# Row stacks of the last two head groups: copies on SyncE's queue in place of selector products

**Profile.** The page is one execution under the profiler, slowest core; times in us unless marked ns, Lnnn a source line. Parts: engine busy times, 40 slices in busy tenths (PEclk is TensorE's granted clock), DMA queues, the critical chain, the costliest instruction groups (busy, mean ns, idle before and its releaser), DMA issues. The chain is left out here.

```text
span 271.7 us, 4266 instructions; the slowest of 8 cores (269.9 to 271.7 us)
## 1 busy us (share of the span) xinstructions
PE 234.0 (86%) x1459; PEld 189.2 (70%) x1459; DVE 187.4 (69%) x376; ACT 159.1 (59%) x313; POOL 146.8 (54%) x174
## 2 busy tenths in 40 slices
PE   7959179997669989689899899988999799999991
PEld 7848047675546667557668545466999799999990
DVE  3946999799737899987647523365437966777753
ACT  5683195722563786675545898846596175566521
POOL 5262508977630877656693254483772456687102
PEclk9997757999799999799999999999999869889998
DMA  6896000000000000000079920000006544460001
GB/s 158 254 348 235 0 1 0 4 0 0 0 4 1 1 0 0 0 4 0 0 177 326 320 111 0 2 0 2 2 0 168 149 148 109 154 204 2 0 2 39
DMA packets 3333, 19.88 MB, mean 73 GB/s; under 512 B 1008, under 2 KB 1264, under 8 KB 2032
## 3 DMA queue, kind: packets, MB, share of 16 engines
q1 hardware_dynamic: 3312, 19.61, 23.7%
HBM read 19.34 MB, written 0.26 MB: 72 GB/s over the span
## 5 line engine op out<-in xcount | busy, mean ns | idle before, releaser
L86 PE MATMUL ffn_bank<-ffn_xT_hi,all_w_lo 128*128 128x256 f32 (+2 forms) x136 | 40.8, 300 | 0.0
L320 POOL TENSOR_TENSOR all_w_lo<-all_w,third_w_hi 128x512 fp32r<-128x512 f32 x16 | 22.4, 1432 | 14.9 <-ACT third_w_hi L316 14.9
L320 POOL TENSOR_TENSOR all_w_lo<-all_w,ffn_w_hi 128x512 fp32r<-128x512 f32 x16 | 22.0, 1408 | 14.5 <-ACT ffn_w_hi L316 14.5
L86 PEld LDWEIGHTS ffn_bank<-ffn_xT_hi,all_w_lo 128*128 128x128 f32 (+1 forms) x136 | 27.2, 200 | 0.5
L437 ACT ACTIVATE ffn_h_hi<-ffn_h 128x512 fp32r<-128x512 f32 x16 | 10.1, 632 | 28.5 <-DVE ffn_h L519 28.5
L1299 POOL TENSOR_TENSOR ffn_h_lo<-ffn_h,ffn_h_hi 128x512 fp32r<-128x512 f32 x14 | 19.0, 1354 | 8.8 <-ACT ffn_h_hi L1353 8.7
L84 PE MATMUL ffn_bank<-ffn_xT_hi,ffn_w_hi 128*128 128x256 f32 x64 | 19.5, 305 | 1.7 <-DVE ffn_h L519 1.7
L891 POOL TENSOR_TENSOR attn_at<-attn_at,attn_tri 128x256 f32<-128x256 f32 (+1 forms) x12 | 10.9, 918 | 17.7 <-ACT attn_at L951 17.7
L522 DVE TENSOR_TENSOR ffn_h_lo<-ffn_h,ffn_h_hi 128x512 fp32r<-128x512 f32 x16 | 11.7, 734 | 11.2 <-ACT ffn_h_hi L437 11.2
L85 PE MATMUL ffn_bank<-ffn_xT_lo,ffn_w_hi 128*128 128x256 f32 x64 | 19.3, 302 | 0.0
L84 PE MATMUL ffn_bank<-ffn_xT_hi,third_w_hi 128*128 128x256 f32 x64 | 18.2, 285 | 0.7 <-DVE ffn_xT_lo L250 0.7
(11 more groups left out here) (373 smaller groups left out, 789.3 us busy)
## 6 DMA issues: line engine op xcount, KB each, us to landing
all_w<-w SPq DMA_DIRECT2D x8, 1536.0 KB, 9.3
all_w<-w SPq DMA_DIRECT2D x1, 3216.0 KB, 19.2
attn_staged<-w SPq DMA_DIRECT2D x3, 512.0 KB, 8.7
all_w<-w SPq DMA_DIRECT2D x1, 1024.0 KB, 21.8
all_x<-x SPq DMA_DIRECT2D x2, 256.0 KB, 3.5
attn_staged<-w SPq DMA_DIRECT2D x1, 280.0 KB, 5.4
out<-all_x SPq DMA_DIRECT2D x2, 128.0 KB, 2.0
all_carry<-carry SPq DMA_DIRECT2D x1, 0.5 KB, 10.7
```

The costliest lines, as they stand in the source:

```text
L86: return pe.matmul(out, w_lo, x_hi, start=False, stop=stop, skip_group_check=True)
L320: return eng.tensor_tensor(self.lo[:, at, cols], self.staged[:, at, cols], self.hi[e % len(self.hi)][:, cols], ALU.subtract)
```

**Timings so far.**

| what | value |
|---|---|
| time, median of 3 runs (lowest to highest) | 272.92 us (272.56 to 273.17) |
| the profiled execution's own time | 273.48 us |
| its span, slowest of 8 cores (all: 269.9 to 271.7) | 271.7 us |
| TensorE busy | 234.0 us (86%) |
| VectorE / ScalarE / GpSimd busy | 187.4 / 159.1 / 146.8 us |
| the store of 128 KB at the end, from issue to landing | 2.0 us |
| score products of the attention stage, first to last | 152.9 to 174.7 us |

**Task.**

```python
q = _feature_map(q, gamma, beta)        # layer norm over the 16 features of a head
k = _feature_map(k, gamma, beta)
q = q * D ** (-0.5)
attn = jnp.einsum('bqhd,bkhd->bhqk', q, k) ** 2
attn = jnp.where(mask, attn, 0.0)       # lower triangle
o = jnp.einsum('bhqk,bkhd->bqhd', attn, v)
z = jnp.sum(attn, axis=-1)
o = o / (jnp.swapaxes(z, 1, 2)[..., None] + EPS)
return o.reshape(b, t, H * D) @ Wo.T
```

**Modification.** For groups 2 and 3, step "R" is left out of the list, so that no engine makes these stacks from selector products. Instead SyncE, having issued the loads of the next layer's weights, waits for the constants and the three `c_lo` blocks. It then issues 16 SBUF to SBUF copies for each pair of heads, 64 in all, of 16 rows each (1 KB a row into `stack_q`, 2 KB a row into `stack_k`). Ahead of group n it waits until the scores of group n - 2 are done. The first score product of each pair in these groups waits for all 16 copies of the pair.

```diff
@@ -698,6 +698,7 @@
 
 
 
+STACK_BY_DMA = 2
 AHEAD_PIECES = [(e, cols) for e in range(AHEAD4) for cols in UP_PIECES + DOWN_PIECES]
 ON_DVE = 2
 ON_POOL = len(AHEAD_PIECES) - ON_DVE
@@ -741,7 +742,7 @@
             for n in range(NG):
                 for i in range(NS):
                     yield "S", n, i
-                    if i < 4 and n + 1 < NG:
+                    if i < 4 and n + 1 < STACK_BY_DMA:
                         yield "R", n + 1, i
                     if n and i in P_AT:
                         yield "P", n - 1, P_AT.index(i)
@@ -795,6 +796,7 @@
         s_clo = c.sem("qk_lo")
         s_rf = c.sem("stack_full")
         s_stack = {"q": c.sem("q_stacked"), "k": c.sem("k_stacked")}
+        s_stacked = [c.sem(f"stacks_landed{i}") for i in range(PAIRS3 * STACK_BY_DMA, PAIRS3 * NG)]
         s_sc = c.sem("scores_full")
         s_at = c.sem("scores_squared")
         s_mask = c.sem("scores_masked")
@@ -850,10 +852,33 @@
 
             return slice(slot * P // 2, (slot + 1) * P // 2)
 
+        STACK_DMAS = 16
+
+        def stack_pair(sp, pair):
+
+            chunk, first = pair // 4, 2 * (pair % 4)
+            for head in range(2):
+                src = slice((first + head) * D3, (first + head + 1) * D3)
+                for r in range(REP):
+                    dst = slice((head * REP + r) * D3, (head * REP + r + 1) * D3)
+                    k_half, q_half = c_hi if r < 2 else c_lo, c_lo if r % 2 else c_hi
+                    n, i = pair // PAIRS3 % 2, pair % PAIRS3
+                    sp.dma_start(stack_q[dst, n, i, head, :].bitcast(F32),
+                                 q_half[src, 0, chunk * OWN:(chunk + 1) * OWN].bitcast(F32))\
+                      .then_inc(s_stacked[pair - PAIRS3 * STACK_BY_DMA], 16)
+                    sp.dma_start(stack_k[dst, n, i, :].bitcast(F32), k_half[src, 1 + chunk, :].bitcast(F32)).then_inc(s_stacked[pair - PAIRS3 * STACK_BY_DMA], 16)
+
         with nc.Block() as block:
             @block.sync
             def _(sp):
                 prefetch(sp)
+                sp.wait_ge(s_const, 20)
+                sp.wait_ge(s_clo, 3)
+                for n in range(STACK_BY_DMA, NG):
+                    if n >= 2:
+                        sp.wait_ge(s_sc, NS * (n - 1))
+                    for i in range(PAIRS3):
+                        stack_pair(sp, PAIRS3 * n + i)
 
             @block.gpsimd
             def _(pool):
@@ -1104,8 +1129,11 @@
                     if what == "S":
                         if part < PAIRS3:
 
-                            pe.wait_ge(s_stack["q"], 2 * (PAIRS3 * n + part + 1))
-                            pe.wait_ge(s_stack["k"], PAIRS3 * n + part + 1)
+                            if n < STACK_BY_DMA:
+                                pe.wait_ge(s_stack["q"], 2 * (PAIRS3 * n + part + 1))
+                                pe.wait_ge(s_stack["k"], PAIRS3 * n + part + 1)
+                            else:
+                                pe.wait_ge(s_stacked[PAIRS3 * (n - STACK_BY_DMA) + part], 16 * STACK_DMAS)
                         pair, j = SCORES[part]
                         m = NS * n + part
                         if m >= 3:
```

**Effect.** Slower: a run takes 12.5% more time than it did.

The kernel with the copies takes 307.17 us (median of 4, 306.68 to 307.35) against 272.92 us for the kernel before, run beside it: ratio 1.1254, 95% interval 1.1231 to 1.1276. It is slower by 34.25 us. The forecast was 290 us, with a range of 279 to 302.

The account below looks back on a forecast made before the run. TensorE was taken to pace the head groups, waiting for stacks whose 64 copies SyncE issues one after the other: 272.9 + 16 (shift of the end) + 1 (lower granted clock) = 290 us, range 279 to 302.

Parts of the forecast that it names:

- What bounds the stage: Attention head groups: TensorE sets the pace; without selector products groups 1 and 2 would win 1.35 us if stacks came on time.
- The copies come late and SyncE goes on without a pause: SyncE's 64 copies: first issue at about 157.4 us, no pause, last pair lands at 186.3 us, its product stood at 170.1.
- The price of an issue: SyncE's queue: 0.42 us taken per copy issue, so 64 issues are 26.9 us and the end moves by 16 us.
- The clock behind the wait: TensorE behind its waits for stacks: idle time of some microseconds lowers the granted clock, 1 us added.
- The two terms: Forecast sum: 16 us shift from 64 issues at 0.42 us each, and 1 us for a lower granted clock.
- The way to the other side: SyncE's issues priced by rows, 0.04 us per copy: all lands in time, kernel ends at 271.6 us; chance of faster 0.05.

**Why the direction was right and the time too low.**

**Main cause.** The changed kernel is slower by 34.25 us (307.17 against 272.92) because SyncE issues the 64 copies one after the other, at 0.63 us from one to the next, and TensorE has to wait for the last of them. The string runs from 158.3 to 200.1 us on the slowest core. The first score product of the last pair of heads, which needs the last 16 copies, starts at 201.5 us instead of 171.4. It is the number of copies that costs, not the bytes: with the same rows moved by 16 copies of 64 rows the kernel took 273.92 us, and with 32 copies, for the last group of heads alone, 292.0 us.

**What bounds the stage: right.** The forecast said that TensorE sets the pace of the head groups, and that leaving out the selector products would win 1.35 us if the stacks came on time. With neither products nor copies the kernel took 271.53 us against 273.22, a gain of 1.7 us (95% interval 0.9 to 2.5). Two small readings were off, and the forecast time does not use them: 16 selector products go, eight from each of two groups, and not eight in all; and 163.6 us is where the first pair of group 2 stood, while the second pair, of which the forecast spoke, stood at 164.2 us.

**The copies come late and SyncE goes on without a pause: right.** The first issue was expected at 157.4 us and came at 158.3. The last copy was expected 2 us behind the end of the string; it landed 2.0 us behind the start of its issue, 1.4 us behind the string's end.

**The price of an issue: this step failed.** The forecast took 0.42 us for each of the 64 issues, between the 0.38 us step behind a load of 8 KB and 0.58 us for one of 1.5 MB. Each copy took 0.59 us and the step was 0.63. With one long issue (1.1 to 1.7 us) and one gap of 0.4 us in the string of each of the eight cores, 64 issues cost 41.8 us on the slowest core in place of 26.9: 14.9 us too few, most of the 17 us by which the forecast fell short. Of the two prices that had been read, the value taken lay nearer the cheaper one, that of a small transfer. But size is not what the price of these copies goes by: rows of 1 KB and of 2 KB, 16 rows and 64 rows all cost 0.59 to 0.60 us. The range ended close above the dearer of the two prices (26 us of shift, so about 300 us), though the trace of the kernel before held dearer issues of small loads. On SyncE's queue (start, duration) stand 0.71 us for 0.5 KB and 0.74 and 1.33 us for 8 KB:

```profile
3.59 0.71 SPq L1740 DMA_DIRECT2D all_carry<-carry  x1
...
5.88 0.74 SPq L286 DMA_DIRECT2D all_route_bias<-bias  x1
...
78.78 1.33 SPq L648 DMA_DIRECT2D third_beta<-beta  x1
```

The Trainium skill, in "Perfetto Trace Analysis" under "What 'DMA-bound' means", names this case: a kernel can be bound on the issuing sequencer, whose track is then solid with DMA slices, and those slices are the making of descriptors, not the movement of data. The trace agrees as far as it shows this: SyncE's track is all but solid for 41.8 us, while the transfer engines are 0.16 to 0.17 busy in TensorE's waits. In "DMA: Bandwidth & Descriptors", under "Issuing engines are not separate DMA queues", the Trainium skill calls the time to initiate a transfer usually small relative to the transfer. Here it is not small: one copy takes 0.59 us to initiate and lands 2.0 us after its issue began, and as the copies land side by side while the issues stand in line, one pair's 16 copies take 10 us to initiate.

**The clock behind the wait: right in kind, too small.** 1 us was added for a lower granted clock; on the slowest core it is 3.7 us. From the end of the last wait to the output projection it takes 10.9 us at a granted clock of 0.56, where it took 7.2 us in the kernel before. With TensorE kept busy through that wait by 43 products that nobody reads, the same 77 products took 6.9 us at a clock of 1.00 on that core. Measured from the first transpose behind the wait, the stretch then took 6.52 to 6.54 us on all eight cores, against 7.70 to 10.26 us in the changed kernel. The kernel's time fell only to 305.51 us, and its trace shows these products holding the last score product back by about 1.8 us on the core with the longest span. So the 3.7 us are shown in the trace, and only in part in the time.

The two terms put right give 290 + 14.9 + 2.7 = 307.6 us, against 307.17 measured. That this comes so near is partly luck: the later first issue (0.9 us more), the earlier landing (0.6 us less) and the place where the last pair's score product stood in the kernel before, 171.4 us on this core and not 170.1 (1.3 us less), are not in this sum.

**The way to the other side** was an issue priced by its rows, 0.04 us for 16 rows. The runs refute it: 16 rows cost 0.59 us and 64 rows 0.60.

**What to carry to other kernels.**

Price a string of copies by the number of issues on one queue times the step from one to the next, with a range as wide as the issues in the whole trace, and set that against the time until the data are wanted; here the 16 copies of one pair of heads needed 10 us where a group of two pairs is worked off in 5 to 5.5. Small pieces that a matrix product gathers in one pass can be dear as separate copies, so count the copies before the bytes: 64 copies cost 34 us here, and 16 copies of the same bytes 0.7 us (0 to 1.3). Where a wait of some microseconds is put ahead of TensorE's work, add the lower clock behind it too, here up to 3.7 us. Whether sharing the copies between the queues of two engines would have saved the time was not tried.

**What the runs showed that was not expected.**

An issue took SyncE 0.59 us for 16 rows of 1 KB, 0.59 us for 16 rows of 2 KB and 0.60 us for 64 rows, but 0.33 us for the router's load of 8 KB from HBM and 0.74 and 1.33 us for two other loads of 8 KB. What makes the difference was not tried. Nor is it known what the one issue of 1.1 to 1.7 us is: it is the 9th of the 64 on four cores and the 37th or 38th on the other four. The gap of 0.4 us stands between the 48th and the 49th copy on all eight cores. With copies for the last group alone, 32 in all, neither appears on any core; with 16 copies of 64 rows one issue takes 1.0 to 1.7 us again.

On the slowest core the granted clock had fallen by the end of each of the four waits, which left TensorE idle for 4.9 to 9.5 us: the product behind each of them took 0.79 or 0.80 us, against 0.50 at full clock. With TensorE kept busy by 34 unread products for all but the last 0.3 to 2.2 us ahead of the last awaited product, the clock fell all the same on three cores, while five kept full clock through the same stretch. On core 2 it was 0.98 for the first 1.5 us after work had begun again, and 0.58 on the mean of the next 8 us. The three had 2.11 to 2.24 us of idle time there, the five 0.31 to 2.08 us.
